# Zero products on TensorE in the gaps ahead of each normalised x of a decoder kernel

**Trace summary.** How to read it: one execution, slowest core, us unless ns; L and a number is a source line. 1 busy time by engine, 2 the same in 40 slices (tenths; PEclk the granted TensorE clock), 3 DMA queues, 4 the chain that set the end, 5 groups by cost and what they waited for, 6 DMA issues and landing times.

```text
span 145.4 us, 3233 instructions; the slowest of 8 cores (139.9 to 145.4 us)
## 1 busy us (share of the span) xinstructions
PE 116.1 (80%) x1288; PEld 85.1 (59%) x1288; DVE 95.6 (66%) x283; ACT 41.0 (28%) x111; POOL 19.7 (14%) x40
## 2 busy tenths in 40 slices
PE   0488986989768799659893698978887699999990
PEld 0365874668557799557672576755665442393280
DVE  5037979586969857747974558688958432477743
ACT  4420322505033333514352450518050300015000
POOL 4002006500033033332000500000000400000011
PEclk9999999689995999977999659999999857999999
DMA  4469899998200000000000000000000000000001
GB/s 105 116 190 300 250 363 308 323 318 308 113 0 0 0 5 2 0 0 0 5 2 0 0 0 5 0 5 0 0 5 0 0 5 0 0 0 7 0 0 36
DMA packets 4742, 10.06 MB, mean 69 GB/s; under 512 B 1396, under 2 KB 3576, under 8 KB 4216
## 3 DMA queue, kind: packets, MB, share of 16 engines
q1 hardware_dynamic: 3736, 9.43, 20.7%
q10 hardware_dynamic: 992, 0.43, 1.1%
HBM read 9.73 MB, written 0.13 MB: 68 GB/s over the span
## 4 chain that ended last, share of the span: by engine, by line
PE 59%; DVE 20%; ACT 6%; issue 5%; POOL 4%; DMA 3%; SPq 1%; POOLq 0%; DVEq 0%
PE s_S L735 8%; PE f_S L735 5%; PE f_Y L766 4%; PE f_T L747 4%; PE f_S L871 4%; DMA s_yT<-in_xT 3%; DVE f_rz L1189 3%; PE f_T L871 3%; PE s_T L871 2%; PE s_S L871 2%; POOL s_rstd L1426 2%; DVE s_mx L1180 2%; DVE s_P L1183 2%; PE s_T L747 2%; DVE s_x L1238 2%
## 5 line engine op out<-in xcount | busy, mean ns | idle before, releaser
L1426 POOL TENSOR_TENSOR f_rstd<-f_ve,con 128x1 f32<-128x1 f32 x6 | 3.3, 548 | 92.5 <-DVE f_ve L1232 92.5
L975 ACT ACTIVATE f_PT<-f_T 128x512 f32<-128x512 f32 x8 | 4.8, 598 | 26.4 <-PE f_T L747 26.4
L735 PE MATMUL f_S<-f_K,f_Q 128*128 128x256 f32 x24 | 8.1, 472 | 0.7 <-DVE f_K L1121 0.7
L1180 DVE TENSOR_REDUCE f_mx<-f_S 128x8 f32<-128x512 f32 x8 | 5.5, 686 | 4.4 <-PE f_S L735 4.3
L802 PE MATMUL f_M<-con,f_x 128*128 128x128 f32 x5 | 1.7, 335 | 7.8 <-DVE f_x L1238 7.8
L1189 DVE RECIPROCAL f_rz<-f_Y 128x64 f32<-128x64 f32 x8 | 4.5, 558 | 5.1 <-PE f_Y L766 4.6
L990 ACT ACTIVATE f_xT<-f_M 128x128 f32<-128x128 f32 x5 | 1.4, 277 | 22.5 <-PE f_M L802 22.5
L735 PE MATMUL s_S<-s_K,s_Q 128*128 128x256 f32 x24 | 7.6, 447 | 0.0
L747 PE MATMUL f_T<-con,f_P 128*128 128x128 f32 x40 | 6.2, 278 | 1.0 <-ACT f_PT L975 0.7
L735 PEld LDWEIGHTS f_S<-f_K,f_Q 128*128 128x128 f32 x24 | 5.5, 235 | 2.2 <-DVE f_K L1121 0.9
L735 PEld LDWEIGHTS s_S<-s_K,s_Q 128*128 128x128 f32 x24 | 5.5, 235 | 1.8 <-issue 0.6
(11 more groups left out here) (326 smaller groups left out, 297.2 us busy)
## 6 DMA issues: line engine op xcount, KB each, us to landing
tw_sb<-in_ff_tw SPq DMA_DIRECT2D x2, 2048.0 KB
w_sb<-in_moe_w SPq DMA_DIRECT2D x2, 1024.0 KB, 11.6
sq<-in_squares SPq DMA_DIRECT2D x1, 704.0 KB, 12.7
base<-in_ff_w SPq DMA_DIRECT2D x2, 256.0 KB
row<-in_rows SPq DMA_DIRECT2D x1, 388.0 KB, 11.0
sq<-in_squares SPq DMA_DIRECT2D x3, 128.0 KB, 5.0
sq<-in_squares SPq DMA_DIRECT2D x1, 256.0 KB, 7.4
row<-in_rows SPq DMA_DIRECT2D x1, 128.0 KB, 7.3
```

The lines of the kernel that those rows point to most:

```text
L735: last = mm(S[:, 256 * qh:256 * qh + 256].rearrange("p (j k) -> p j k", k=SEQ), u.Q[:, 2 * b + qh, :, :].rearrange("p g q -> p (g q)"), (u ...
L975: fn(o, i, ACT.Exp, scale=SCALE).then_inc(s.sem["free_T"], 1)
L1180: v.tensor_reduce(mx, S[:, :].rearrange(rows8, k=SEQ), AX.X, ALU.max).then_inc(s.sem["rowmax"], 1)
L1426: tt(u.rstd[:, :], u.ve[:, :], C("neghalf"), ALU.pow).then_inc(s.sem["rstd"], 1)
```

**Timings so far.**

- time, median of 3 runs: 147.54 us (145.64 to 147.72)
- profiled execution, its own time: 147.42 us
- its span on the slowest core (3): 145.4 us
- spans of the 8 cores: 139.9 to 145.4 us
- mean granted TensorE clock of the cores: 0.916 to 0.962
- PE busy, slowest core: 116.1 us (80%)
- DVE busy: 95.6 us (66%)
- ACT, POOL busy: 41.0 us (28%), 19.7 us (14%)
- share of the chain that ended last: PE 59%, DVE 20%, ACT 6%, POOL 4%, DMA 3%

**Task.**

```python
x = layernorm(x + causal_attention(x))            # a0
x = layernorm(x + cross_attention(x, ctx, mask))  # c0
x = layernorm(x + top2_moe(x))                    # m0: 8 experts, squared ReLU
x = layernorm(x + gated_retention(x))             # r1: rotary, decay
h = causal_self_attention(x)                      # s1
x = layernorm(x + cross_attention(h, ctx))        # c1
x = layernorm(x + merged_ffn(x))                  # f1: weights merged per batch by a gate, GELU
```

**Modification.** A zero bf16 tile of 128 x 512 is filled by DVE's first instruction. PE multiplies it by itself into the bank S, which nobody reads in between: 7 products at the program's start ahead of the wait for the first weights, 2 ahead of the first projection of stream s, and, once S is free, 3 to 11 products ahead of the wait for stream f's normalised x and 1 or 2 ahead of stream s's. `previous` is changed so that it also answers for a stage that does not itself signal the semaphore.

```diff
+BUSY_FIRST = 7
+BUSY = {"a0": (3, 1), "c0": (5, 1), "m0": (9, 2), "r1": (11, 1), "c1": (5, 1)}
...
+        self.place = {stage: i for i, stage in enumerate(stages)}
...
     def previous(self, name, stage):
-        ev = self.events[name]
-        i = [s for s, _ in ev].index(stage) - 1
-        return ev[i][1] if i >= 0 else None
+        earlier = [total for other, total in self.events[name] if self.place[other] < self.place[stage]]
+        return earlier[-1] if earlier else None
...
+        blank = sb("blank", [128, 512], BF16)
+        blanked = semaphore("blanked")
...
+            def keep_busy(bank, times):
+
+                for _ in range(times):
+                    mm(bank[:, :], blank[:, 0:128], blank[:, :], start=True, stop=True)
+
...
                         if l == "r1":
                             pe.wait_ge(made, 1)
+                        if l == "a0" and who:
+                            keep_busy(S, 2)
                         wait_source(s, l, k, w)
...
                     elif name == "xt":
 
+                        if due := w.before(s, "free_S", stage):
+                            pe.wait_ge(s.sem["free_S"], due.count)
+                        keep_busy(S, BUSY[l][who])
                         if due := w.done(s, "x", ("ln2", l, 0, k)):
                             pe.wait_ge(s.sem["x"], due.count)
...
+            pe.wait_ge(blanked, 1)
+            keep_busy(streams[1].bank["S"], BUSY_FIRST)
             pe.wait_ge(loaded_qk0, 16)
             program(pe, emit)
...
+            v.memset(blank[:], 0.0).then_inc(blanked, 1)
             for s in streams:
                 for u in s.own:
                     v.memset(u.V[:], 0.0)
```

**Effect.** Run time went down by 4.0%.

| | before | after |
|---|---|---|
| time, median | 147.08 us (4 runs) | 141.15 us (4 runs, 140.88 to 144.06) |
| ratio after to before | | 0.960, 95% interval 0.951 to 0.970 |
| span of the slowest core, profiled execution | 145.4 us (core 3) | 138.8 us (core 2) |
| spans of the 8 cores | 139.9 to 145.4 us | 135.2 to 138.8 us |
| mean granted clock of the cores | 0.916 to 0.962 | 0.975 to 0.999 |

The change takes 5.9 us off, about half of what was forecast.

The account below looks back on a forecast made before the run. PE was taken to bound the kernel after each normalisation, running slowly: 10 us from restored clock plus 1 to 2 us at the start, less some for remaining falls and DVE, gave 11 us net, 147.5 to 136.5 us, range 133 to 141.5.

Parts of the forecast that it names:

- the products themselves cost almost nothing: Waits ahead of normalised x: eleven blank products, 2.4 us, fit the 2.63 us gap; perhaps 0.5 us cost in all.
- The strongest way to the other side: Waits filled: zero products do not hold the clock and run at half speed; about 154 us; chance of slower 0.03.
- some 85% counts: Half-clock stretches: of 12 us that full clock would save on core 3, some 85% lies on the chain, making 10 us.
- DVE would become the limit: Behind the faster scores: DVE becomes the limit, part of what is taken off to reach 11 us net; not sized separately.
- some off for stretches where the clock still falls: Remaining half-clock stretches: an unsized deduction, taken together with DVE's, leaving 11 us net.
- The start was forecast at 1 to 2 us: Program's start: it is slow too, and speeding it up adds 1 to 2 us to the gain.

**Why the prediction was right in direction and too large in size.**

The kernel went from 147.08 to 141.15 us. The main cause is the one forecast: TensorE's clock fell to its lower level in or behind light stretches, and products that nobody reads, streamed in the waits, keep it up for most of the time. The number that shows it: with the same products at the same places cut to 8 columns, the kernel took 147.39 us, 1.002 times the time before (interval 0.998 to 1.007), with mean clocks of the cores back at 0.916 to 0.941; with 512 columns it took 141.15 us, at 0.975 to 0.999. The Trainium skill's page "TensorE: Matmul & The Clock Gate", Part 1, says that the array runs at one of two speeds, 1.2 and 2.4 GHz, chosen by how busy it has lately been; the granted clock here, 0.50 or 1.00 in every undivided stretch, agrees.

That the products themselves cost almost nothing also held: eleven of them took 2.32 us in a wait of 2.63 us, x was still waited for behind them, and on every core and at every layer PE took up x 0.06 us after it was written, as before. The strongest way to the other side, that products of zeros do not hold the clock, did not come: they do.

The size was off: 11 us forecast, 5.9 us measured. That 141.15 us still lies inside the range given, 133 to 141.5 us, is owed to the width of the range and not to the sum. Two terms were mis-sized.

The first is "some 85% counts", the share of the half-clock time that was to come back, which made 10 us of 12. It was worked out from two cores of the kernel before: core 7 spent 13 us less than core 3 at the half clock, which should make it 6.4 us shorter (half of the 13.2 us is 6.6 us), and it was 5.5 us shorter. But these spans contain the start, of whose slowness the granted clock shows nothing, and there core 7 (the second line) was 1.7 us ahead of core 3 (the first) when PE came to stream s's first transposition of x:

```profile
24.61 0.33 PE L802 MATMUL s_M<-con,s_x 128*128 128x128 f32 x1 [0.42 <-DVE s_x L1238]
...
22.93 0.33 PE L802 MATMUL s_M<-con,s_x 128*128 128x128 f32 x1 [0.42 <-DVE s_x L1238]
```

Behind that point core 7 was only 3.8 us shorter, 58% of 6.6 us, and the other six cores against core 7 give 34 to 57%; with 58%, the 10 us would have been 7 us. The change bears this out: on core 0, with no fall left after it until PE had done, 10.2 us were to be had behind the start and 5.8 us came, 57%. What did not come back lay under another engine's work or in waits. In the MoE (m0) it was all of 1.7 us, since DVE's routing ended last there. In the retention (r1) it was 0.7 of 2.2 us, for the most part because a fall began 1.0 us before its end, when PE was waiting for x. In the self- and cross-attention of the second layer (s1, c1) it was 1.3 of 2.9 us, in part because ACT's query copies took over: with half of them left out, the way from x to the first scores fell from 3.85 to 3.03 us on every core, and the two layers together by about 0.5 us. What holds the rest is not shown. That DVE would become the limit was foreseen but not priced, and ACT was not named.

The second is "some off for stretches where the clock still falls", at most 1 us in that sum. After the change the clock still fell on 7 of 8 cores, and the time is that of the slowest. Cores that kept 0.995 and above took 135.2 to 137.3 us (4 of 32 in four executions); those at 0.96 to 0.98 took 138.2 us and more. One fall came later than before: on core 3 it moved from under the MoE's routing, where it cost nothing, onto the experts' products, where it cost 2.6 us. In the last feed-forward (f1) a fall cost 1.7 us on each of five cores.

How much each is worth can be told roughly. In one execution of a kernel with more products all 8 cores kept the clock, and it took 138.92 us, 8.0 us less than the 146.92 us before. So of the 5.1 us that were missing, some 3 us are the first term and some 2 us the second; this is an estimate and rests on one execution and on a kernel with some products more.

The start was forecast at 1 to 2 us and is worth 2.0 us alone (145.06 us with only its products), and the products ahead of x are worth 4.4 us alone (142.68 us). The start's gain did not come on every core: on core 2, the slowest of the profiled execution, the input of stream s came late by DMA, and the start gave 0.1 us.

It stays open why adding products did not bring the time further down in most executions: with two such kernels it was 139.66 to 143.93 us and 138.92 to 141.93 us. In the traces the falls stood elsewhere, and PE had stalls of 0.86 to 2.50 us; the slower executions of the first of these two kernels were not traced.

**What to carry to other kernels.**

Before pricing a slow clock, go stretch by stretch and ask which engine ends last at full clock; only the part that PE alone bounds comes back, here 57% of it on the core that kept the clock. Two cores compared by their whole spans mix in what has nothing to do with the clock; compare them behind the point where they part for another reason. With eight cores the slowest counts, so a fall that one core in eight still has is paid wherever PE bounds the stretch. And filler products are instructions too: fill what the trace shows falling, then look for what the fall and the instruction stream do next.

**What the runs showed of the hardware.**

- A busy PE is no guarantee of the clock. In one execution with more products added, core 0 was busy 4.00 of every 4.00 us from 108 to 120 us and the clock fell to 0.50 near 120.6 us. What ran there were merges with 32-column weight tiles and then products of 8 and 64 columns. On core 2 the same sequence, a microsecond later, kept the clock. Likewise, ahead of the second layer's self-attention, eleven products of 8 columns did not hold it and eleven of 512 did.
- The record of the granted clock reads 1.00 from the first microsecond, while on core 2 the seven blank products at the start took 3.17 us (0.45 us each) and ten of the same shape later 2.32 us (0.23 us each). At the start this record is not to be trusted; the durations show the slow clock.
- In a kernel with more products, PE stood for 0.86 to 2.50 us in the midst of products that wait for nothing, on 7 of 8 cores at the same instruction, ahead of 21.5 to 23.6 us; in a second such kernel it did so for 1.13 to 1.41 us on 5 of 8. In the kernel before no core had it there, and after the change one did, for 0.77 us ahead of 22.84 us. All 13 stalls stand behind the same number of instructions, 443 or 444 records of TensorE and its weight loads from the start, though the work there is a blank product in one kernel, a transposition in another and a projection in the third. So they go by the place in the instruction stream and not by the work; the other traces pass that place without such a stall. All six cores of the three traced kernels whose clock fell between 23 and 28 us had such a stall just ahead; the seven other cores with the stall kept the clock. At that time the DMA engines moved some 230 to 340 GB/s, and the queue of instructions moved 10 or 11 packets of about 16 KB in the run. That PE was waiting for its instructions is argued from this, not shown. The Trainium skill's page "Runtime: NRT & Kernel Launch", section "Instruction fetch mechanics", says that a sequencer fetches its instructions in blocks over a DMA queue of its own and that crossing a block is mostly hidden; if that is what these stalls are, it was not hidden here.
